# Time mixing in another order of work, and the rounded parts of the feed-forward summed by TensorE

## The edit

In the time mixing the projection is split: receive and key first, with a semaphore of their own, then value and gate behind the last band of scores. TensorE now sums the values ahead of turning the gated tile, and projects out at the end of the step. VectorE weighs all four bands ahead of the normalisation of the heads, and adds the result of a tile one step later (depth 5). The turned-back sums get another PSUM bank. In the feed-forward VectorE makes three eight-bit operands from the bfloat16 product and its bfloat16 half; GpSimd's subtraction, VectorE's doubling and adding and one of ScalarE's two halvings are gone, and TensorE sums the parts itself: near x W + near_half x 2W + clipped_half x (-2W), 24 matmuls for 8. GpSimd makes 2W and -2W once.

```diff
--- before.py
+++ after.py
@@ -2355,12 +2355,12 @@
         k_made, r_made = map(chunks, parts(made_t))
         v_made, gate_made = parts(made)
         y_made_t = parts(y)[0].rearrange("p (c b n) -> p c b n", c=CD, n=SEQ)
-        y_flat, y_made = parts(y)[1], parts(y)[1].rearrange("p (h d) -> p h d", h=HEADS)
+        y_flat, y_made = parts(turned)[1], parts(turned)[1].rearrange("p (h d) -> p h d", h=HEADS)
         gated_turned_at, result = parts(end)
 
         cleared = sem("cleared")
         xn_ready, xt_ready, xt_kept, mixes_ready = sem("xn_ready"), sem("xt_ready"), sem("xt_kept"), sem("mixes_ready")
-        made_ready, rk_kept, vg_kept = sem("made_ready"), sem("rk_kept"), sem("vg_kept")
+        rk_made, vg_made, rk_kept, vg_kept = sem("rk_made"), sem("vg_made"), sem("rk_kept"), sem("vg_kept")
         scores_ready, att_ready = sem("scores_ready"), sem("att_ready")
         y_t_ready, y_t_kept, y_ready = sem("y_t_ready"), sem("y_t_kept"), sem("y_ready")
         head_var_ready, head_root_ready = sem("head_var_ready"), sem("head_root_ready")
@@ -2431,23 +2431,24 @@
                 dve.wait_ge(tile_added, t + 1)
                 moments.gather(dve, t)
 
-            def step(done, back, front, ahead):
+            def step(last, done, back, front, ahead):
                 if ahead:
                     deviations.normalise(xn[:], ahead[0]).then_inc(xn_ready, 1)
-                if done:
-                    centre(*done)
                 if back:
                     weigh(*back, range(RING))
-                if done:
-                    scale_and_gate(*done)
+                if last:
+                    add_tile(*last)
                 if back:
                     weigh(*back, range(RING, BANDS))
                 if ahead:
+                    dve.wait_ge(xt_kept, ahead[0] + 1)
+                if done:
+                    centre(*done)
+                    scale_and_gate(*done)
+                if ahead:
                     mix(*ahead)
-                if done:
-                    add_tile(*done)
-
-            staggered(dve, step, 4, order, 9 + 2 + 5)
+
+            staggered(dve, step, 5, order, 9 + 2 + 5)
             moments.finish(dve)
 
         @block.scalar
@@ -2460,33 +2461,34 @@
                 if ahead:
                     act.wait_ge(xt_ready, ahead[0] + 1)
                     nc.scalar.copy(xn_t[:].rearrange("p c b s -> p (c b s)"), xn_turned).then_inc(xt_kept, 1)
+                if front:
+                    t, u = front
+                    act.wait_ge(rk_made, t + 1)
+                    for i in range(STACK):
+                        nc.scalar.activation(r_apart[u][:, i, :, :], r_made, ACT.Copy, scale=band_rows[:, i:i + 1])
+                    nc.scalar.copy(k_t[u][:], k_made).then_inc(rk_kept, 1)
                 if done:
                     t, u = done
                     act.wait_ge(head_var_ready, t + 1)
                     nc.scalar.activation(head_root[u][:], head_var[u][:], ACT.Sqrt).then_inc(head_root_ready, 1)
                 if front:
                     t, u = front
-                    act.wait_ge(made_ready, t + 1)
-                    for i in range(STACK):
-                        nc.scalar.activation(r_apart[u][:, i, :, :], r_made, ACT.Copy, scale=band_rows[:, i:i + 1])
-                    nc.scalar.copy(k_t[u][:], k_made).then_inc(rk_kept, 1)
+                    act.wait_ge(vg_made, t + 1)
+                    for s in range(PAIR):
+                        rows = slice(s * SEQ, (s + 1) * SEQ)
+                        for i in range(STACK):
+                            at = s * PAD + i * D
+                            nc.scalar.copy(v_apart[u][rows, :, :].rearrange("p (g i) d -> p i g d", i=STACK)[:, i, :, at:at + D],
+                                           v_made[rows, :].rearrange("p (g i d) -> p i g d", i=STACK, d=D)[:, i, :, :])
+                if back:
+                    t, u = back
+                    act.wait_ge(y_t_ready, t + 1)
+                    nc.scalar.copy(y_t[:], y_made_t).then_inc(y_t_kept, 1)
                 if done:
                     act.wait_ge(gated_turned, done[0] + 1)
                     nc.scalar.copy(gated_t[:], chunks(gated_turned_at)).then_inc(gated_kept, 1)
                 if front:
-                    t, u = front
-                    nc.scalar.activation(gate[u][:], gate_made, ACT.Silu)
-                    for s in range(PAIR):
-                        rows = slice(s * SEQ, (s + 1) * SEQ)
-                        for i in range(STACK):
-                            at = s * PAD + i * D
-                            last = nc.scalar.copy(v_apart[u][rows, :, :].rearrange("p (g i) d -> p i g d", i=STACK)[:, i, :, at:at + D],
-                                                  v_made[rows, :].rearrange("p (g i d) -> p i g d", i=STACK, d=D)[:, i, :, :])
-                    last.then_inc(vg_kept, 1)
-                if back:
-                    t, u = back
-                    act.wait_ge(y_t_ready, t + 1)
-                    nc.scalar.copy(y_t[:], y_made_t).then_inc(y_t_kept, 1)
+                    nc.scalar.activation(gate[front[1]][:], gate_made, ACT.Silu).then_inc(vg_kept, 1)
 
             staggered(act, step, 4)
 
@@ -2498,19 +2500,22 @@
                     last = nc.tensor.transpose(xn_turned[:, c * P:(c + 1) * P], xn[:, c * P:(c + 1) * P], ident[:])
                 last.then_inc(xt_ready, 1)
 
-            def project(t, u):
+            def project_rk(t, u):
                 pe.wait_ge(mixes_ready, t + 1)
-                pe.wait_ge(vg_kept, t + 1)
                 for n, dst in ((RECEIVE, r_made), (KEY, k_made)):
                     for m in range(CD):
                         for c in range(CD):
-                            nc.tensor.matmul(dst[:, m, :], weights[n][:, c, m * P:(m + 1) * P], mixes[u][:, n, c, :],
-                                             start=(c == 0), stop=(c == CD - 1))
+                            last = nc.tensor.matmul(dst[:, m, :], weights[n][:, c, m * P:(m + 1) * P], mixes[u][:, n, c, :],
+                                                    start=(c == 0), stop=(c == CD - 1))
+                last.then_inc(rk_made, 1)
+
+            def project_vg(t, u):
+                pe.wait_ge(vg_kept, t + 1)
                 for n, dst in ((VALUE, v_made), (GATE, gate_made)):
                     for c in range(CD):
                         last = nc.tensor.matmul(dst, mixes[u][:, n, c, :], weights[n][:, c, :],
                                                 start=(c == 0), stop=(c == CD - 1))
-                last.then_inc(made_ready, 1)
+                last.then_inc(vg_made, 1)
 
             def score_bands(t, u, bands):
                 pe.wait_ge(rk_kept, t + 1)
@@ -2561,6 +2566,7 @@
 
             def project_out(t, u):
                 pe.wait_ge(gated_kept, t + 1)
+                pe.wait_ge(tile_added, t)
                 for c in range(CD):
                     last = nc.tensor.matmul(result, gated_t[:, c, :], weights[4][:, c, :], start=(c == 0),
                                             stop=(c == CD - 1))
@@ -2572,17 +2578,19 @@
                 if ahead:
                     turn_x(*ahead)
                 if front:
-                    project(*front)
+                    project_rk(*front)
                 if back:
                     score_bands(*back, range(RING, BANDS))
+                if front:
+                    project_vg(*front)
+                if back:
+                    sum_values(*back)
                 if done:
                     turn_gated(*done)
                 if back:
-                    sum_values(*back)
+                    turn_y(*back)
                 if done:
                     project_out(*done)
-                if back:
-                    turn_y(*back)
 
             staggered(pe, step, 4)
 def l1_feed_forward(nc, io, keep):
@@ -2601,19 +2609,20 @@
         sb, ps, sem = room.sbuf, room.psum, room.sem
         both = lambda make, name, *args: [make(f"{name}{u}", *args) for u in range(2)]
         w_in, w_out = keep["ff_w_in"], keep["ff_w_out"]
-        rounding = Rounding(nc, room)
+        w_twice, w_minus = sb("w_twice", [P, HC, DIM], BF16), sb("w_minus", [P, HC, DIM], BF16)
         deviations = Deviations(nc, room, keep)
         xn, xn_t = both(sb, "xn", [P, DIM]), both(sb, "xn_t", [P, CD, P], FP8)
         gate, gelu = both(sb, "gate", [P, HIDDEN], BF16), both(sb, "gelu", [P, HIDDEN], BF16)
         linear, product = both(sb, "linear", [P, HIDDEN], BF16), both(sb, "product", [P, HIDDEN], BF16)
-        rounded, result = both(sb, "rounded", [P, HC, P], BF16), sb("result", [P, DIM], BF16)
+        half, result = both(sb, "half", [P, HIDDEN], BF16), sb("result", [P, DIM], BF16)
+        near, near_half, clipped_half = (both(sb, name, [P, HIDDEN], FP8) for name in ("near", "near_half", "clipped_half"))
         turn, raised = both(ps, "turn", [P, 512]), [ps(f"raised{n}", [P, HIDDEN]) for n in range(2)]
```

(38 more changed lines are left out.)

## The program it belongs to

```python
def _L1_attn_ref(x, ...):            # time mixing, 32 heads of 8 features
    xx = jnp.pad(x, ((0, 0), (1, 0), (0, 0)))[:, :T] - x
    xk, xv, xr, xg = (x + xx * time_maa_n for n in "kvrg")
    r, k, v = xr @ Wr.T, xk @ Wk.T, xv @ Wv.T          # split into heads
    g = jax.nn.silu(xg @ Wg.T)
...
    att = rc @ kc * w_mat                              # decay matrix, lower triangular
    yc = att @ vc + rc @ state * wb
...
    mu = jnp.mean(y, axis=-1, keepdims=True)
    var = jnp.mean(jnp.square(y - mu), axis=-1, keepdims=True)
    yn = ((y - mu) / jnp.sqrt(var + EPS)).reshape(B, T, C) * gamma + beta
    out = yn * g @ Wo.T
    return out

def _L1_ffn_ref(x, w_gating, w_linear):                # 256 -> 1024 -> 256
    def _qdot(x, w, out_dtype=BF16):
        return jnp.dot(x.astype(E4M3), w.astype(E4M3), preferred_element_type=out_dtype)
    ff_gate = _qdot(x, w_gating[0])
    gate_value = jax.nn.gelu(ff_gate)
    ff1 = _qdot(x, w_gating[1])
    activations = gate_value * ff1
    outputs = _qdot(activations, w_linear)
    return outputs
...
    x = x + _L1_attn_ref(_layernorm(x, axis=-1), ...)
    x = x + _L1_ffn_ref(_layernorm(x, axis=-1), ...)
```

## Where the time went without the edit

| | |
|---|---|
| time before, median of 3 | 2686.83 us (2681.96 to 2696.82) |
| the profiled execution | 2687.37 us, span 2685.6 us, mean granted TensorE clock 0.916 |
| busy in the span: TensorE, VectorE | 2306.9 us (86%), 2087.0 us (78%) |
| busy in the span: ScalarE, GpSimd | 1395.4 us (52%), 1505.5 us (56%) |
| time mixing | from 2292 us to 2549 us of the span |
| feed-forward | from 2549 us to the end |

### Its profile

How to read it: one execution, slowest core, us unless ns; L and a number is a source line. 1 busy time by engine, 2 the same in 40 slices (tenths; PEclk the granted TensorE clock), 3 DMA queues, 4 the chain that set the end, 5 groups by cost and what they waited for, 6 DMA issues and landing times. The chain is left out here.

```text
span 2685.6 us, 50876 instructions
## 1 busy us (share of the span) xinstructions
PE 2306.9 (86%) x16041; PEld 1237.0 (46%) x16041; DVE 2087.0 (78%) x3863; ACT 1395.4 (52%) x2743; POOL 1505.5 (56%) x1059
## 2 busy tenths in 40 slices
PE   7999599999999999999996786499999688688654
PEld 4444123222233232322223555499998466566443
DVE  6888677887777877777775995788887887577677
ACT  2111265555555555555552443488887565344365
POOL 1766477777777777777763442377776763000022
PEclk9999699999999999999997885699999699788887
DMA  5000000000000000000000001577886210000000
GB/s 187 1 0 0 24 25 24 19 19 22 24 24 24 24 24 24 24 24 24 18 6 0 1 0 36 214 270 266 265 262 186 64 49 22 1 0 0 1 8 24
DMA packets 57401, 149.76 MB, mean 56 GB/s; under 512 B 15024, under 2 KB 31216, under 8 KB 51056
## 3 DMA queue, kind: packets, MB, share of 16 engines
q0 software_dynamic: 14352, 88.49, 10.1%
q1 hardware_dynamic: 42976, 60.39, 7.6%
HBM read 119.67 MB, written 16.52 MB: 51 GB/s over the span
## 5 line engine op out<-in xcount | busy, mean ns | idle before, releaser
L944 ACT ACTIVATE xa0a_probs<-xa0a_score 128x512 f32<-128x512 f32 (+1 forms) x832 | 456.0, 597 | 412.4 <-PE xa0a_score L1037 411.6
L791 DVE TENSOR_REDUCE xa0a_part_max<-xa0a_wide 128x1 f32<-128x400 f32 (+1 forms) x1024 | 516.8, 565 | 160.0 <-PE xa0a_wide L1015 160.0
L742 POOL TENSOR_TENSOR xa0a_pool_added<-xa0a_pool_added,xa0a_probs 128x1024 f32<-128x1024 f32 x224 | 553.9, 2473 | 45.8 <-ACT xa0a_probs L944 31.8
L1048 PE MATMUL xa0a_value<-xa0a_probs,xa0a_values 128*64 128x512 f32 (+1 forms) x1664 | 443.1, 617 | 0.0
L1035 PE MATMUL xa0a_score<-xa0a_q_twice,xa0a_k_parts 128*128 128x512 f16 (+1 forms) x832 | 321.3, 386 | 10.7 <-ACT xa0a_probs L944 9.5
L1037 PE MATMUL xa0a_score<-xa0a_q_shift,xa0a_k_ones 128*128 128x512 f16 (+1 forms) x832 | 316.3, 380 | 0.0
L1035 PEld LDWEIGHTS xa0a_score<-xa0a_q_twice,xa0a_k_parts 128*128 128x128 f16 (+1 forms) x832 | 81.4, 98 | 357.6 <-ACT xa0a_probs L944 296.8
L742 POOL TENSOR_TENSOR xa0a_pool_added<-xa0a_probs 128x1024 f32<-128x1024 f32 x32 | 75.3, 2353 | 266.3 <-ACT xa0a_probs L944 266.3
L1867 PE MATMUL moep_made<-moep_x_t,moep_in_hi 128*128 128x256 f16 x1316 | 199.5, 275 | 4.4 <-issue 2.8
L1730 POOL TENSOR_TENSOR moep_hidden_lo<-moep_hidden,moep_hidden_hi 128x256 f16<-128x256 f32 x141 | 139.2, 1000 | 60.6 <-ACT moep_hidden_hi L1762 59.9
L1015 PE MATMUL xa0a_wide<-xa0a_k_parts,xa0a_q_twice 64*128 64x401 f16 (+1 forms) x512 | 142.6, 342 | 18.5 <-DVE xa0a_part_max L791 12.9
(11 more groups left out here) (349 smaller groups left out, 5189.9 us busy)
## 6 DMA issues: line engine op xcount, KB each, us to landing
xa_kv<-in_ctx SPq DMA_DIRECT2D x32, 384.0 KB
lowered_rows<-moep_result SPq DMA_DIRECT2D x47, 256.0 KB, 3.1
xa0a_q_twice<-xa_queries SPq DMA_DIRECT2D x64, 128.0 KB, 2.3
xa0f_tall<-in_fold_tall SPq DMA_DIRECT2D x16, 384.0 KB, 3.0
xa0a_q_shift<-xa_queries SPq DMA_DIRECT2D x32, 128.0 KB, 2.2
keep_x<-in_x SPq DMA_DIRECT2D x4, 512.0 KB, 6.7
token_rows<-moer_rows SPq DMA_DIRECT2D x16, 128.0 KB, 1.7
keep_w_gating<-in_w_gating SPq DMA_DIRECT2D x1, 2048.0 KB, 15.1
```

Of the source, the lines that this page charges most:

```text
L742: nc.gpsimd.tensor_tensor(pool_added[:], so_far[:], probs[(c + j) % SLOTS][:], ALU.add).then_inc(pool_adds, 1)
L791: nc.vector.tensor_reduce(part_max[:, i // 4, i % 4:i % 4 + 1], wide[(FILLS + i) % RING][:, 0:n], AX_X, ALU.max).then_inc(wide_read, 1)
L944: nc.scalar.activation(probs[slot][0:rows, half * HALF_Q:(half + 1) * HALF_Q], score[half][0:rows, :], ACT.Exp).then_inc(probs_ready, 1)
L1048: last = nc.tensor.matmul(value[half * D_C:(half + 1) * D_C, :], values[j][0:n, c, :], probs[(c + j) % SLOTS][0:n, half * HALF_Q:(half + 1 ...
```

## On the chip

Faster: a run takes 1.3% less time than it did.

The changed kernel took 2655.45 us (median of 4, 2644.03 to 2657.56) against 2686.18 us (median of 4) before: a ratio of 0.9867, 95% interval 0.9849 to 0.9885, so 31 to 41 us less. The profiled execution is the quickest of the four (2644.03 us, span 2641.7 us).

The account below looks back on a forecast made before the run. The prediction took VectorE to bound the feed-forward before and TensorE after, with VectorE's chain limiting the time mixing. It summed 2687 - 29 (feed-forward) - 16 (time mixing) = 2642 us, range 2625 to 2666 us.

Parts of the forecast that it names:

- VectorE bounds the feed-forward, and its passes are stretched by GpSimd.: Feed-forward before: VectorE sets 6.5 us a tile; GpSimd's subtraction stretches a clip from 0.69 to 2.50 us.
- TensorE becomes the bound at 5.7 us a tile, and its clock rises towards 1.: Feed-forward after: TensorE needs 5.7 us a tile, VectorE 4.0 us; granted clock rises from 0.76 towards 1.
- Filling and draining take an estimated 17 us; 29 us gone.: Feed-forward: sixteen tiles at 91 us plus 17 us to fill and drain make 108 us, against 137 us.
- In the time mixing the new order fills TensorE's wait for the gated tile; half of it, 16 us, is gained.: Time mixing: sum of values moves into TensorE's 2.1 us wait a step; half credited, 1.0 us a tile, 16 us.
- The step that the prediction gave, 13.5 us with VectorE's chain as the limit: Time mixing: VectorE's chain of weighing, centring, root, gating and mixing, with its gaps, limits a step to about 13.5 us.
- The prediction's other side: Feed-forward clock stays low, about 10 us a tile, costing 25 us; time mixing gives nothing: 2710 us; slower got 0.02.

## Looking back

### Why the prediction was right, and where it was not

The time fell from 2686.2 to 2655.5 us, inside the range of 2625 to 2666 us and 13 us above the 2642 us that were predicted. The main cause is in the feed-forward, and it is that GpSimd's subtraction is gone: VectorE's passes are no longer held up beside it, and no pass waits for its result. With only this stage changed the kernel was 26 us faster (2666.0 for 2691.8 us). When a subtraction of the same size, on data that nobody needs, was put back beside the new feed-forward, the stage went from 110.0 to 149.0 us and the whole kernel back to the time of before (ratio 0.9989, 0.9975 to 1.0004). That run shows what the holding up costs in the new loop; how the gain against the kernel before divides between the holding up, the wait for the result and the pass saved is not shown by a run. The smaller part is in the time mixing, 15.5 us of 260.5 (17 us by the medians of a kernel with this stage alone changed), and it comes from TensorE's clock.

Step by step:

- *VectorE bounds the feed-forward, and its passes are stretched by GpSimd.* Right in the main. In the changed kernel's loop the product and the three clips take 0.69 us each; before, in each pair of tiles of the loop, one clip took 2.50 us instead of 0.69 and one normalisation 2.12 us instead of 0.41. In the profile's chain of work that ended last, a pair of tiles was 15.0 us before, 7.6 of them in VectorE, and is 11.0 us now, 3.1 of them in VectorE. The two stretched passes are 3.5 us of the 4.1 that went. But the stretched clip is not a pure loss: the pass behind it, which doubles and adds, needed the result of that very subtraction, so VectorE would have waited about as long without being held up. Only the normalisation, 1.7 us a pair, was held up for nothing. A pass that starts while GpSimd's instruction runs ends when that has ended, 0.15 us behind it for the normalisation and 0.55 us for the clip. The Trainium skill's page "SBUF — State Buffer", section "Who interferes with whom", says this of GpSimd and of VectorE in its two-port modes: "Whoever issues first gets the shared pair for the whole instruction; the other fully blocks". The traces agree: while GpSimd made 2W and -2W in 5.38 and 5.37 us, three normalisations of 0.41 us needed 11.12 us.
- *TensorE becomes the bound at 5.7 us a tile, and its clock rises towards 1.* The pace (5.5 us a tile) and the clock (1.00 in the loop) came as forecast, the bound only nearly. TensorE is busy for 4.9 us a tile, not 5.7, since matmuls of neighbouring groups overlap (the 24 sums take 2.62 us in the chain, not three times 1.04), and once a pair it waits 1.08 us for the normalised tile. The chain of a pair passes through TensorE for only 4.0 of 11.0 us; it goes on through GELU and the halving on ScalarE (1.7 us) and through the clips, the addition and the normalisation on VectorE (3.1 us), and the rest is hand-overs. So the pace is that of a ring of three engines, and that it came so near 5.7 us is in part luck. In the loop each eight matmuls of the second product now ran at 2.4 GHz (1.04 us); before, every second tile's ran at 1.2 GHz (1.91 us).
- *Filling and draining take an estimated 17 us; 29 us gone.* Too much by 3 us: 25.7 us. Sixteen tiles at 5.5 us are 88 us, so filling and draining took 22 us of the 110.0, not 17. This term left out the making of 2W and -2W, which GpSimd does at the very start of the stage. It holds back the first normalisations, and the first matmul starts 8.6 us behind the start of the rstd, GpSimd's first work of the stage. With the two weights made by ScalarE it starts 3.5 us behind it, and the stage takes 103.6 instead of 110.0 us. A stall of 11 us on VectorE was worth 6.4 us. It was in the diff, and the same mechanism that the prediction named for the loop applied to it.
- *In the time mixing the new order fills TensorE's wait for the gated tile; half of it, 16 us, is gained.* The sum was right (15.5 us) and the step behind it wrong, so the number was luck. The wait did not go: 2.1 us a step before, 2.3 us after. It moved. Before, the sum of values came behind it and ran slowly (53.5 us for 16 tiles; the granted clock from 2416.4 to 2423.4 us, behind the wait, was 0.55). Now the sum comes ahead of it and runs at full clock (35.0 us), and only the turning back and the projection out come behind it; they are slow in every other step and cost 7.4 us more in all. The step that the prediction gave, 13.5 us with VectorE's chain as the limit, was near: from one normalisation to the next it is 13.6 us on average, 14.4 before, and 13.3 with TensorE's wait filled with idle products in the new order. Which engine closes the loop there is not shown.

Stretched passes of VectorE in one pair of tiles of the kernel before (start us, us, engine, line, op):

```profile
2603.28 2.01 POOL L178 TENSOR_TENSOR ff_above<-ff_near_half,ff_clipped_half 128x1024 f32<-128x1024 fp8e4 x1 [8.38 <-ACT ff_near_half L174]
2603.33 2.50 DVE L168 TENSOR_SCALAR ff_clipped<-ff_product 128x1024 f32<-128x1024 bf16 x1
...
2605.76 1.21 DVE L186 SCALAR_TENSOR_TENSOR ff_rounded<-ff_above,ff_near 128x1024 bf16<-128x1024 f32 x1
...
2608.22 2.00 POOL L178 TENSOR_TENSOR ff_above<-ff_near_half,ff_clipped_half 128x1024 f32<-128x1024 fp8e4 x1 [2.93 <-ACT ff_near_half L174]
2608.25 2.12 DVE L250 TENSOR_SCALAR ff_xn<-keep_x,keep_moments,ff_rstd 128x256 f32 x1 [0.38 <-DVE keep_x L2664]
```

The clock of TensorE in the kernel before, in the two stretches that follow the wait (columns: window, length, busy us, PEclk, DMA share, GB/s):

```profile
2402.20:2408.00 5.80, 5.57 (x88) 0.71 0.00 0
2416.40:2423.40 7.00, 6.79 (x86) 0.55 0.00 0
```

and in the changed kernel the work behind the wait in a slow step, then the sum of values in two steps (PEclk is the third number from the end):

```profile
2405.20:2409.00 3.80, 3.78 (x28) 2.54 (x34) 2.87 (x12) 2.04 (x3) 0.00 (x0) 0.55 0.00 0
2387.70:2389.90 2.20, 2.12 (x65) 1.95 (x64) 1.68 (x7) 1.56 (x11) 0.00 (x0) 1.00 0.00 0
2400.80:2403.00 2.20, 2.16 (x65) 1.95 (x64) 1.68 (x7) 1.57 (x10) 0.00 (x0) 1.00 0.00 0
```

That the clock is the cause, and not the neighbours, is shown by the old order with its wait filled by nine idle products a step: the sum of values took 2.08 us a tile there too, the time mixing 235.3 us instead of 260.5, and the kernel 2664.3 us instead of 2691.8. The same filling in the new order gave 237.1 us. So the new order as such brings nothing once the clock is kept up (its steps are 13.3 us, those of the old order 12.9); what it brought was a shorter piece of work in the slow time. The Trainium skill's page "TensorE: Matmul & The Clock Gate", section "Loop structure matters more than you think", says that whether matmuls stay warm is settled by the loop nest; the trace agrees, with an order of the parts of one step that moved the stage's clock from 0.82 to 0.88.

The prediction's other side was that the clock stays low in the feed-forward and the time mixing gives nothing, 2710 us. It did not come about, but the run with the idle subtraction shows how near it was: with two stretched passes in a pair of tiles the clock was 0.79 and the stage 149 us.

What stays open is a difference of some 10 us. The changed kernel's other three executions took 2654 to 2658 us, 10 to 14 us more than the profiled one that the stage lengths are from, and no trace of them was taken. The start of the time mixing moved by up to 10 us between profiles, with nothing changed ahead of it, which could account for most of it; this was not shown. The same difference shows where runs are set against the changed kernel: ScalarE's weights shortened the feed-forward by 6.4 us and the filling the time mixing by 7.9 us, and both kernels lie 13 to 14 us below the changed kernel's median.

### What to carry to other kernels

- Price an operation on GpSimd by whom it stops, not by whether anybody waits for its result: here an unused subtraction of about 2.3 us a tile cost 39 us in 16 tiles, more than the change had gained there. This holds for one-time work too: look at which stage is just starting when it runs, and give it to an engine that is idle then and holds up nobody (ScalarE made the same two weights in 3.8 us instead of 10.7 us, and the first normalisations beside it took their usual 0.4 us).
- When TensorE waits in every step, look at what follows the wait and at which clock. If the wait can't be removed, put the longest run of matmuls ahead of it, or fill it with matmuls that nobody reads; here the filling shortened the stage by 25 us in the old order, and the reordering 15.5 us.
- Three times the matmuls on a TensorE that had been idling can be cheaper than the work on other engines that they replace; count them at the clock that the new loop will have, and then look for the ring of engines that sets the pace.

### What was not expected of the hardware

- The waits that brought the clock down are short, 2.1 to 2.3 us out of a step of 14 us, and TensorE was busy for three quarters of the stage (196 of 257 us). What followed such a wait then ran for several us at a granted clock of 0.55, nearly all of it at 1.2 GHz.
- The clock's part is three quarters of the wait itself. In twelve steady steps of the old order TensorE waited 24.8 us, and with the wait filled twelve steps took 18.6 us less (12.9 us each instead of 14.4), although the idle products did nothing for the gated tile.
- GpSimd needs 5.38 us to scale 128x2048 bfloat16 values, ScalarE 1.9 us.
